# Later slots for the scores, the values' projection and the sum's turn in a fused attention and mixture-of-experts kernel

## The edit

Six constants move work by one slot or two, and two new names make the slot of the scores and that of the sum's turn separate constants.

- Scores and the maximum over them go from slots 0, 3, 6, 9 to 1, 4, 7, 10, and the subtraction of the maximum from 1, 4, 7, 10 to 2, 5, 8, 11.
- The first layer norm's moments go from slot 10 to 9 and its normalising (`XN1`) from 12 to 11.
- The values' projection (`V_OUT`) goes from slot 13 to 14. There it stands behind the first turn of probabilities (slot 13) and ahead of the second (slot 14).
- TensorE turns the finished sum of the experts (`turn_out`) in slot 13 instead of 12. VectorE's `residual`, which reads that turn, keeps slot 12.
- The move of the keys (`K_MOVE`) is issued at slot 10 instead of 11.

```diff
-    TURN_C, K_OUT, K_MOVE = 2, 5, 11
-    NORM1, XN1, V_OUT, TURN_X, Q_OUT, V_MOVE = 10, 12, 13, 15, 17, 19
+    TURN_C, K_OUT, K_MOVE = 2, 5, 10
+    NORM1, XN1, V_OUT, TURN_X, Q_OUT, V_MOVE = 9, 11, 14, 15, 17, 19
...
-    SCORE_EVERY = 3
+    SCORE_EVERY, SCORE_AT = 3, 1
     EXP = SCORE_EVERY * PAIRS
...
-    W_TURN, OUT = 2, EXP
+    W_TURN, OUT, TURN_OUT = 2, EXP, EXP + 1
...
-                if slot < EXP and slot % SCORE_EVERY < 2:
+                if slot < EXP and slot % SCORE_EVERY >= SCORE_AT:
                     r = slot // SCORE_EVERY
                     sc = pair_bank(g, r)[:].rearrange("p s (j k) -> p (s j) k", k=SEQ)
-                    if slot % SCORE_EVERY == 0:
+                    if slot % SCORE_EVERY == SCORE_AT:
...
             def back(g, odd, slot, beside):
-                if slot < EXP and slot % SCORE_EVERY == 0:
+                if slot < EXP and slot % SCORE_EVERY == SCORE_AT:
...
-                if slot == OUT and not first:
+                if slot == TURN_OUT and not first:
                     turn_out(g - 1)
```

## The program it belongs to

```python
x = x + xattn(layernorm(x), ctx, ctx, Wq, Wk, Wv)
x = x + ffn(layernorm(x), router_w, up_w, down_w)

# xattn: q, k, v = relu(in @ W.T); per head softmax(8 ** -0.5 * q @ k.T) @ v, no output projection
# ffn:   w = top-4 of softmax(x @ router_w), normalised to sum 1
#        out = sum over the 4 experts of w[e] * (gelu(x @ up_w[e]) @ down_w[e])
```

## Where the time went without the edit

| of the profiled execution | before |
|---|---|
| its own time | 1186.77 us |
| its span in the profile | 1185.0 us |
| TensorE matmuls busy | 1103.7 us (93%) |
| VectorE busy | 959.6 us (81%) |
| GpSimd busy | 702.3 us (59%) |
| ScalarE busy | 688.6 us (58%) |
| mean granted TensorE clock | 0.986 of full speed |

### One profiled run, no edit

How to read it: one execution, slowest core, us unless ns; L and a number is a source line. 1 busy time by engine, 2 the same in 40 slices (tenths; PEclk the granted TensorE clock), 3 DMA queues, 4 the chain that set the end, 5 groups by cost and what they waited for, 6 DMA issues and landing times.

```text
span 1185.0 us, 18686 instructions
## 1 busy us (share of the span) xinstructions
PE 1103.7 (93%) x5987; PEld 918.4 (78%) x5987; DVE 959.6 (81%) x1937; ACT 688.6 (58%) x1110; POOL 702.3 (59%) x559
## 2 busy tenths in 40 slices
PE   3466999999999999999999999999999999999997
PEld 2365878888887878888787888878788888878875
DVE  6465898887889888888888888888888888887876
ACT  2133666565666656556665755656575665666564
POOL 4125476664747566474756557485655748566683
PEclk9977999999999999999999999999999999999999
DMA  6954362624335262433527243352724345350000
GB/s 144 120 58 41 42 57 45 49 36 48 39 53 55 46 57 32 46 40 52 53 45 62 34 42 42 51 50 45 63 36 42 41 50 49 46 45 10 1 10 9
DMA packets 132927, 55.95 MB, mean 47 GB/s; under 512 B 86240, under 2 KB 131680, under 8 KB 132832
## 3 DMA queue, kind: packets, MB, share of 16 engines
q1 hardware_dynamic: 131872, 53.70, 39.1%
q0 software_dynamic: 384, 0.53, 0.6%
q10 hardware_dynamic: 576, 0.52, 0.3%
HBM read 12.78 MB, written 4.19 MB: 14 GB/s over the span
## 4 chain that ended last, share of the span: by engine, by line
PE 53%; DVE 14%; SPq 12%; DMA 9%; issue 6%; POOL 3%; ACT 1%; ACTq 0%; DVEq 0%; POOLq 0%
SPq L328 12%; DMA q_rows<-q_lo 9%; PE p_m L1003 8%; PE p_u L893 6%; PE p_y L893 5%; PE p_u L895 5%; PE p_u L894 5%; PE p_y L895 5%; PE p_y L894 5%; PE p_s L969 4%; PE p_s L985 4%; DVE probs L753 2%; DVE xn L666 2%; DVE h_hi L867 2%; PE p_y L1050 1%
## 5 line engine op out<-in xcount | busy, mean ns | idle before, releaser
L513 POOL TENSOR_TENSOR h_lo<-h_full,h_hi 128x512 fp32r<-128x512 f32 x256 | 345.0, 1353 | 272.2 <-DVE h_hi L867 249.4
L599 ACT ACTIVATE h_full<-p_u 128x512 f32<-128x512 f32 x512 | 307.3, 600 | 337.6 <-PE p_u L895 328.3
L870 DVE TENSOR_TENSOR h_lo<-h_full,h_hi 128x512 fp32r<-128x512 f32 x256 | 242.7, 954 | 41.3 <-ACT h_hi L604 37.8
L893 PE MATMUL p_u<-x_hi,up_hi 128*128 128x512 f32 x512 | 217.2, 424 | 0.0
L893 PE MATMUL p_y<-h_hi,dn_hi 128*128 128x512 f32 x512 | 205.3, 401 | 2.8 <-DVE h_lo L870 1.0
L895 PE MATMUL p_u<-x_hi,up_lo 128*128 128x512 f32 x512 | 202.2, 395 | 0.0
L894 PE MATMUL p_u<-x_lo,up_hi 128*128 128x512 f32 x512 | 201.7, 394 | 0.0
L895 PE MATMUL p_y<-h_hi,dn_lo 128*128 128x512 f32 x512 | 201.7, 394 | 0.0
L894 PE MATMUL p_y<-h_lo,dn_hi 128*128 128x512 f32 x512 | 201.1, 393 | 0.0
L867 DVE CAST h_hi<-h_full 128x512 fp32r<-128x512 f32 x272 | 132.7, 492 | 22.5 <-ACT h_full L599 20.3
L604 ACT ACTIVATE h_hi<-p_u 128x512 fp32r<-128x512 f32 x240 | 143.0, 596 | 0.0
(11 more groups left out here) (131 smaller groups left out, 1636.7 us busy)
## 6 DMA issues: line engine op xcount, KB each, us to landing
k_rows<-k_hi SPq DMA_DIRECT2D x124, 64.0 KB
k_rows<-k_lo SPq DMA_DIRECT2D x124, 64.0 KB
q_rows<-q_hi SPq DMA_DIRECT2D x124, 64.0 KB
q_rows<-q_lo SPq DMA_DIRECT2D x124, 64.0 KB
c_in<-in_ctx_dram SPq DMA_DIRECT2D x16, 256.0 KB, 9.2
x_in<-in_x_dram SPq DMA_DIRECT2D x16, 256.0 KB, 9.2
v_rows<-v_sb SPq DMA_DIRECT2D x64, 64.0 KB, 5.6
out_dram<-c_in SPq DMA_DIRECT2D x16, 256.0 KB, 5.3
```

The costliest lines, as they stand in the source:

```text
L513: nc.gpsimd.tensor_tensor(h_lo[:, slot % NH, :], h_full[:, slot % NH, :], f32(h_hi[:, slot % NH, :]), ALU.subtract).then_inc(h_lo_pool, 1)
L599: nc.scalar.activation(h_full[:, slot % NH, :], p_u[:, slot % 2, :], ACT.Gelu_apprx_tanh).then_inc(h_full_ready, 1)
L870: nc.vector.tensor_tensor(h_lo[:, slot % NH, :], h_full[:, slot % NH, :], f32(h_hi[:, slot % NH, :]), ALU.subtract).then_inc(h_lo_dve, 1)
L893: nc.tensor.matmul(out, lhs_hi, rhs_hi, start=start, stop=False)
```

## Measured

Change in run time: +0.70%.

The changed kernel takes 1195.98 us, the median of four runs (1193.47 to 1196.52), against 1187.15 us before: a ratio of 1.0070, 95% interval 1.0053 to 1.0088. It is slower by 8.8 us, and the forecast was 8 us faster. The profiled execution took 1195.65 us, with a span of 1193.8 us.

The account below looks back on a forecast made before the run. The prediction took TensorE to bound the steady part, with only its waits to be won: 1187.1 - 7 - 3 + 2 = 1179 us, with 1171 to 1187 us in 8 of 10 cases.

Parts of the forecast that it names:

- TensorE bounds the steps, and only its waits can be won: Steady part: TensorE's matmuls follow one another; the change's worth is the waits it closes, less new ones.
- The second turn's wait for the copy of the first closes, 7 of 10.1 us: Second turn of probabilities: its wait for VectorE's copy, 10.1 us in 14 places, shrinks by 7 us.
- The scores' short waits for the queries close, 3 us: Scores: of 24.2 us waiting for the queries' moves, one long wait is 10.6 us; closing short ones gains 3 us.
- The normalising has to leave its queue in time, though the subtraction now moves into the same slots: VectorE's queue: moving the projection alone would not help; normalising a slot earlier lets VectorE reach its copy sooner.
- 2 us off for fuller slots: VectorE's slots 11 and 12: new waits there cost 2 us of the gain.
- The feared loss: VectorE's residual waits for slot 13's turn, last subtraction late: first copy 0.7 us later in some 14 steps, 1197 us; slower 0.11.

Follow-up runs that it names:

- the start repaired: The changed kernel with the values' projection of group 1 alone put back ahead of the first turn of probabilities, before the steps begin: 1190.73 us.

## Afterwards

### Why the prediction was wrong

The main cause of the loss: the normalising of the input, moved from slot 12 to 11, stands ahead of the last subtraction of the scores on VectorE, TensorE's first turn (transposition) of the probabilities has to wait for that subtraction, and the values' projection, which used to run at that place, had been moved behind the turn. The wait is 1.2 us in most steps, and 2.6 us in the first one, where the normalising took 3.06 us. With the normalising alone put back to slot 12 the kernel took 1180.18 us instead of 1195.98, 15.8 us less and 7.0 us under the kernel before. A second cause is the start, the stretch ahead of the steps: with the values' projection put back ahead of the first turn there alone, the kernel took 1190.73 us, 5.25 us less.

- **TensorE bounds the steps, and only its waits can be won: right for the steps, incomplete for the start.** No work was added, yet TensorE was busy 10.5 us longer (1114.2 against 1103.7 us), because part of it ran at its lower clock: 16 attention matmuls of the start took 3.47 us instead of 1.96. The forecast had no term for the clock.
- **The second turn's wait for the copy of the first closes, 7 of 10.1 us: right, and the gain was larger.** The changed kernel has no such wait left.
- **The scores' short waits for the queries close, 3 us: right.** Over the span that wait fell from ten times to two. But the 24.2 us before held two long waits and not one, 10.2 and 10.6 us, so the short ones were 3.4 us. The second long one fell to 1.33 us, which was no gain, as TensorE was 7.8 us late ahead of it.
- **"The normalising has to leave its queue in time, though the subtraction now moves into the same slots": the step that failed.** The forecast followed VectorE only to its copy of the first turn, and took 2 us off for fuller slots. It did not ask what TensorE's first turn itself waits for. Before, the last subtraction ended at 398.04 us in the step shown, about 3 us ahead of the first turn, and no wait worth a line showed that the two were tied. Three moves together used up that distance: the scores a slot later, the normalising (2.09 us in the step shown) ahead of the subtraction, and the projection no longer in front of the turn. Waits at the first turn came to 21.3 us in all (0.6 us before), against the 2 us allowed.
- **The normalising did not have to leave at all.** With it alone put back to slot 12, it stands ahead of the copy as in the kernel before. The copy ended at 404.94 us in the step shown, and TensorE was busy until 405.37 us with the projection that now stands in front of the second turn. So the wait for the copy stayed closed; the move that made the loss bought nothing there.
- **Any one of the three moves taken back removes most of the wait in the steps.** Scores back to their slots: 1184.15 us. Projection back to slot 13: 1182.53 us. Normalising back to slot 12: 1180.18 us. Each is faster than the kernel before. So none of them is bad by itself, and the later scores, blamed alone, are refuted: two of these three kernels keep them. Some waits stay: about 0.4 us a step for the exponential with the scores or the normalising put back, and 1.3 us in the first step with the projection put back.
- **The feared loss came near the measured time, 1197 us, but by another path; that is chance.** It named the late subtraction rightly, but took it as a delay of VectorE's first copy, together with a residual (the step that adds the experts' sum) standing idle for its turn. In the step shown the sum was turned by 407.05 us and the residual began at 409.40 us, so it did not wait; the copy behind it ended at 411.21 us, ahead of the second turn at 411.87 us, so it held nothing up. The kernel with the normalising put back keeps the residual's slot, the later turn of the sum, the earlier moments and the earlier move of the keys, and is the fastest of all.
- **The start was left out of the sum.** Ahead of the steps the values' projection of group 1 ran while VectorE did its last subtraction. Moved behind the first turn it left a hole of 2.81 us, put the second turn off by 2.4 us, and the matmuls behind stayed at 1.2 GHz in the profiled execution, until the input of the router was turned 7.8 us late. A lateness of 5.4 us was hidden almost whole by the wait for the queries (with the projection moved out of the way, to slot 18, the kernel took 1191.42 us); the rest of the 7.8 us was not.

How the sum closes: of the 21.3 us of waits at the first turn, 2.8 us lie in the start and 18.5 us in the steps. Against the kernel before, the two waits that closed (10.1 and 3.4 us) pay for most of the 18.5 us, and so the start is 5.25 of the 8.8 us that were lost. Putting the normalising back leaves 6.4 us in the steps, so 12.1 us close, and the matmuls after the first step's hole no longer run slow (8 turns in 1.07 us, where they took 1.97 behind the hole). The spans of the two profiled executions, both with a start at 1.2 GHz, differ by 13.9 us (1193.8 and 1179.9 us). The medians differ by more, 15.8 us, because two of the four runs with the normalising put back took 1178.03 and 1178.67 us at a mean granted clock of 0.986; the other two stand at 0.998 and 0.999, and the four of the changed kernel at 0.996 or 0.997.

### What to carry to other kernels

Work that one engine does while it would have to wait anyway is a filler, and it hides the wait from the profile: before moving it, ask what the next instruction behind it waits for and when that was ready. Moves that are each harmless can use up one and the same distance; taking each back alone shows it, where a single experiment would have named one culprit. And a move made only to keep an engine out of the way is worth trying without. The first passes of a pipeline have their own order and waits, so a change of slots has to be followed there too.

### What the runs showed of the hardware

**TensorE's clock at the start.** In the profiled executions of the three kernels that had the values' projection directly ahead of the two turns, with nothing between these, the attention matmuls went to full speed at 65 to 68 us. In the five with a hole there, or with the projection between the turns, they stayed at half speed until past 83 us, though from 62 to about 79 us TensorE's matmuls followed each other with hardly a gap. Filling the hole with 12 more matmuls did not change it in the profiled execution (1196.06 us), while one of that kernel's four runs took 1190.39 us.

The profile's clock row has full speed for this stretch of the changed kernel (9 in all its slices), and the durations say otherwise; the durations decide. The row does show a fall behind a start that had risen (7 in the third and fourth slice of the kernel before), so the mean granted clock of a whole run was lower when the start had reached 2.4 GHz: 0.985 or 0.986 in those three profiled executions, 0.997 or 0.998 in the five others. By this sign, which for a run without a profile is an inference, the run of 1190.39 us (0.987) had a start at 2.4 GHz. By the same sign the order of the work does not fix the clock: 10 of 26 runs of the kernel before, taken beside the experiments, stand at 0.997 or 0.998, and their median is 1187.7 us against 1187.4 us for the others. There, by this sign, a start at 1.2 GHz costs next to nothing. What decides the clock stays open. The Trainium skill (TensorE: Matmul & The Clock Gate, What's actually happening) says that the number of slow matmuls at a start varies between runs of one kernel; the two groups of mean clocks in the kernel before agree, as far as the inference goes.

**The same hole inside a busy step can lower the clock or not.** In the first step of the changed kernel the eight turns behind the hole of 2.61 us took 1.97 us, and the next matmuls were slow as well (0.78 and 0.63 us, where they took 0.48 and 0.39 us with the start repaired). There, the same turns took 1.10 us behind a hole of 2.60 us; with the projection moved out of the way they took 1.09 us behind 2.59 us, and some 3 us later projection matmuls took 0.41 us instead of 0.28. Behind a hole of 0.84 us (normalising put back) they took 1.07 us.

**VectorE's normalising and GpSimd.** Three of the four instructions of the normalising took 0.34 us and one 1.32 us in the step shown, beside a GpSimd subtraction from 405.14 to 406.47 us. From 140 to 1100 us VectorE's instructions of this line (both layer norms) took 42.6 us with the first one in slot 11 and 34.7 us with it in slot 12 (kernel before) or 34.8 us (changed kernel, put back). The Trainium skill (SBUF — State Buffer, SBUF: two separate sides) says that VectorE and GpSimd share one pair of ports under an exclusive lock: where a VectorE instruction in a two-port mode, or with two inputs in SBUF against a GpSimd instruction that reads SBUF, meets GpSimd, the one that comes second blocks for the whole instruction of the first. The trace agrees, with one instruction of four held by about 1.0 us until GpSimd had ended; in which mode it ran is not shown. The last subtraction, with one input in PSUM, took 1.21 us beside GpSimd, and 1.23 us at the start, where GpSimd was idle. In the step shown the normalising took 2.09 us in slot 11, and 1.49 us with it put back to slot 12. So some 0.6 us of the 1.2 us wait at the first turn may be owed to GpSimd and not to the order alone; that is an estimate, and no run separates the two.
